# Second attention of a four-layer kernel: the upper half is written last in ScalarE's step, and VectorE widens the lower half first

## What was changed

In each step of the second attention ScalarE writes the upper half of tile s - 1 after it has copied the projections and the mix of tile s - 4, where before it did so ahead of them. VectorE widens the lower half of tile s - 3 ahead of the masked maximum of tile s, where before it did so behind it. No instruction is added or removed.

```diff
--- before.py
+++ after.py
@@ -1107,13 +1107,6 @@
                                                       ACT.Exp, bias=neg_max[:, s, r:r + 1], scale=SCALE1,
                                                       accum_out=row_sum[:, s, r:r + 1])
                         last_row.then_inc(exped, 1)
-                    if has_unit(s - 1, first):
-                        t = s - 1
-                        act.wait_ge(normed, at(h, TILES, t + 1))
-                        if t >= 2 or not first:
-                            act.wait_ge(p_turned[t % 2], at(h, 16 * TILES // 2, 16 * (t // 2)))
-                        act.activation(halves[:, t % 2, 0, :], probs[:, t % 4, :, :].rearrange("p n c -> p (n c)"),
-                                       ACT.Copy).then_inc(upper_done, 1)
                     for what, *which in window_ahead(s, last):
                         {"kv": kv_out, "keys": keys_high, "queries": queries_high}[what](*which)
                     if has_unit(s - 4, first):
@@ -1122,6 +1115,13 @@
                         if t >= 2 or not first:
                             act.wait_ge(projected, at(h, TILES, t - 1))
                         act.activation(by_block(a_hi, t), PV[:, :].rearrange("p (b r c) -> p b r c", b=2, r=REP), ACT.Copy).then_inc(a_hi_done, 1)
+                    if has_unit(s - 1, first):
+                        t = s - 1
+                        act.wait_ge(normed, at(h, TILES, t + 1))
+                        if t >= 2 or not first:
+                            act.wait_ge(p_turned[t % 2], at(h, 16 * TILES // 2, 16 * (t // 2)))
+                        act.activation(halves[:, t % 2, 0, :], probs[:, t % 4, :, :].rearrange("p n c -> p (n c)"),
+                                       ACT.Copy).then_inc(upper_done, 1)
 
             turn(0, first=True)
             with act.Fori(1, HKV - 1) as h:
@@ -1176,8 +1176,6 @@
                     for r in range(1, REP):
                         queries_low(0, r)
                 for s in range(TILES + (WINDOW_LAG if last else 0)):
-                    if s < TILES:
-                        maximum(s)
                     if has_unit(s - 3, first):
                         t = s - 3
                         dve.wait_ge(p_turned[t % 2], at(h, 16 * TILES // 2, 16 * (t // 2 + 1)))
@@ -1185,6 +1183,8 @@
                             dve.wait_ge(mixed, at(h, TILES, t - 1))
                         dve.tensor_scalar(pT_lo[:, t % 2, :, :], turned[:, t % 2, 1, :].rearrange("p (b c) -> p b c", b=2),
                                           1.0 / LIFT, None, ALU.mult).then_inc(pT_lo_done, 1)
+                    if s < TILES:
+                        maximum(s)
                     for what, *which in window_ahead(s, last):
                         {"kv": values_low, "keys": keys_low, "queries": queries_low}[what](*which)
                     if has_unit(s - 4, first):
```

## The program it belongs to

```
scores = jnp.einsum('bhnqd,bhnkd->bhnqk', qb, kb) / jnp.asarray(hd, qb.dtype)
...
scores = jnp.where(valid[None, None], scores, neg)
probs = jax.nn.softmax(scores, axis=-1)
out = jnp.einsum('bhnqk,bhnkd->bhnqd', probs, vb)
...
return attn @ Wo
```

## The kernel as it stood

| | before |
|---|---|
| median of 3 runs | 2259.81 us (2257.65 to 2260.24) |
| profiled execution | 2258.11 us, span 2256.2 us |
| busy, whole span | PE 92%, PEld 84%, DVE 72%, ACT 52%, POOL 27% |
| busy from 1640 to 1720 us of the span, in us of 80 | PE 72.06, DVE 46.26, ACT 47.53, POOL 32.92 |
| busy from 1880 to 1960 us, in us of 80 | PE 70.43, DVE 47.36, ACT 48.23, POOL 35.03 |
| granted TensorE clock in these two stretches | 0.96 and 1.00 of full speed |
| upper half written (L1115), from 1700 to 1950 us | 37 times, one each step |

### Its profile

One profiled execution on the slowest core, in us unless ns is written; L12 is line 12 of the kernel. 1 busy time (PEld: TensorE's weight loads), 2 busy tenths in 40 slices (PEclk: granted clock), 3 DMA queues, 4 the chain that ended last, 5 costly groups with the idle time before them and its releaser, 6 DMA issues. The chain is left out here.

```text
span 2256.2 us, 43816 instructions
## 1 busy us (share of the span) xinstructions
PE 2067.8 (92%) x14416; PEld 1893.0 (84%) x14416; DVE 1624.5 (72%) x3999; ACT 1169.3 (52%) x2944; POOL 617.5 (27%) x903
## 2 busy tenths in 40 slices
PE   7999999999999999999999999994788888887971
PEld 7999999999999999999999999983788888875751
DVE  6787887878778787787877878777455555656924
ACT  4554655546545565565655646543455555563120
POOL 4042140421404314043040330301244434430051
PEclk9999999999999999999999999996899999998996
DMA  2000000000000000000000000000224232325055
GB/s 85 1 9 0 9 9 0 9 0 9 9 0 9 0 9 9 0 9 0 9 9 0 9 0 2 0 7 26 61 56 89 56 82 56 62 51 179 1 155 147
DMA packets 103021, 69.88 MB, mean 31 GB/s; under 512 B 71131, under 2 KB 91355, under 8 KB 102963
## 3 DMA queue, kind: packets, MB, share of 16 engines
q1 hardware_dynamic: 99891, 64.97, 11.3%
q0 software_dynamic: 3072, 4.20, 1.0%
HBM read 33.75 MB, written 10.49 MB: 20 GB/s over the span
## 5 line engine op out<-in xcount | busy, mean ns | idle before, releaser
L393 POOL TENSOR_TENSOR l_rotated<-l_rotated,l_crossed 128x128 f32<-128x128 f32 x512 | 223.5, 460 | 1047.1 <-DVE l_crossed L577 1045.0
L541 ACT ACTIVATE l_pT_hi<-TP 128x512 fp32r<-128x512 f32 (+3 forms) x640 | 320.4, 534 | 289.2 <-PE TP L463 284.5
L616 DVE TENSOR_TENSOR l_pT_lo<-TP,l_pT_hi 128x512 fp32r<-128x512 f32 (+3 forms) x640 | 363.5, 604 | 97.5 <-ACT l_pT_hi L541 96.0
L477 PE MATMUL PV<-l_pT_hi,l_v_hi 128*128 128x256 f32 x1152 | 347.4, 302 | 0.0
L479 PE MATMUL PV<-l_pT_hi,l_v_lo 128*128 128x256 f32 x1152 | 325.7, 283 | 0.0
L478 PE MATMUL PV<-l_pT_lo,l_v_hi 128*128 128x256 f32 x1152 | 325.1, 282 | 0.0
L533 ACT ACTIVATE l_probs<-S,l_neg_max 128x128 f32<-128x128 f32 (+15 forms) x256 | 299.1, 1168 | 28.4 <-DVE l_neg_max L607 25.2
L463 PE MATMUL TP<-ident,l_probs 128*128 128x128 f32 x2176 | 299.3, 273 | 2.4 <-DVE l_qk_lo L591 1.8
L450 PE MATMUL S<-l_qk_hi 128*128 128x512 f32 (+2 forms) x640 | 247.0, 386 | 0.0
L463 PEld LDWEIGHTS TP<-ident,l_probs 128*128 128x128 f32 x2176 | 240.8, 141 | 6.2 <-DVE l_qk_lo L591 6.2
L452 PE MATMUL S<-l_qk_hi,l_qk_lo 128*128 128x512 f32 (+2 forms) x640 | 233.1, 364 | 0.0
(11 more groups left out here) (229 smaller groups left out, 4993.1 us busy)
## 6 DMA issues: line engine op xcount, KB each, us to landing
l_w_raw<-in_wqkv SPq DMA_DIRECT2D x16, 384.0 KB, 3.0
moe_wgu<-in_w_gu SPq DMA_DIRECT2D x16, 352.0 KB
routed<-moe_zeros SPq DMA_DIRECT2D x4, 1024.0 KB, 9.2
moe_y_routed<-routed SPq DMA_DIRECT2D x8, 512.0 KB, 7.7
l_late_hi<-l_v_hi SPq DMA_DIRECT2D x28, 128.0 KB, 2.5
l_late_lo<-l_v_lo SPq DMA_DIRECT2D x28, 128.0 KB, 2.4
moe_wdown<-in_w_down SPq DMA_DIRECT2D x16, 176.0 KB
Y<-in_x SPq DMA_DIRECT2D x4, 512.0 KB, 6.2
```

Of the source, the lines that this page charges most:

```text
L393: last = pool.tensor_tensor(rotated[:, t % 4, :, a, :], rotated[:, t % 4, :, a, :], crossed[:, t % 4, :, 1 - a, :], sign)
L477: pe.matmul(PV[:, 0:2 * P], v_hi[:, k, :], hi, start=(k == 0), stop=False)
L541: act.activation(pT_hi[:, to:to + m, (i % 2) * P:(i % 2 + 1) * P], TP[:, n % 3, 0:m * P].rearrange("p (b c) -> p b c", c=P), ACT.Copy).the ...
L616: dve.tensor_tensor(pT_lo[:, to[0], to[1]], TP[:, n % 3, 0:m * P].rearrange("p (b c) -> p b c", c=P), pT_hi[:, to[0], to[1]].bitcast(F32), ...
```

## Expected

It took the ScalarE-VectorE loop to set the pace alongside TensorE. 23 x 0.52 + 41 x 0.1 = 16 us at most, somewhat under half taken: 6 us, giving 2254 us, range 2244 to 2263.

## On the chip

The kernel now needs 0.74% more time.

The changed kernel takes 2275.73 us (median of 3 runs, 2273.84 to 2277.99) against 2259.81 us before: a ratio of 1.0074, with a 95% interval of 1.0051 to 1.0096. It is 15.9 us slower.

What follows compares the result with a forecast made beforehand.

Steps and rivals of the forecast that it cites:

- The loop: Second attention: ScalarE and VectorE hand one loop back and forth; TensorE's waits on it are about 40 us over 64 steps.
- the widening puts 0.41 us into VectorE's part: Second attention: widening the low half, formerly run during ScalarE's exponentials, adds 0.41 us to VectorE's part of each step.
- the later subtraction: GpSimd's subtraction and the transposing DMA follow the upper half, about 1.6 us later; this should stay hidden.
- what the widening takes fits into the wait for the scores: Where VectorE waits for scores (0.74 us average, 13 of 37 steps), the widening fits and a step gains up to 0.52 us.
- What ScalarE's move gave: The upper half, 0.52 us of ScalarE per step, leaves the loop and sits where ScalarE waits for neg_max.
- What I named as the strongest way to the slower side: Transposed halves come too late for the widening, VectorE stands still: 0.2 us in 64 steps, 13 us, 2272 us; slower 0.14.

## Looking back

### Why the prediction was wrong

**The main cause of the measured outcome.** The widening of the lower half, moved ahead of the maximum, ran into GpSimd's subtraction, which ScalarE's move had made late, and stood still until it ended: with both moves in place its mean duration grew from 0.42 to 0.91 us. With that subtraction cut to 16 columns the changed kernel took 2260.00 us and no longer 2275.73, as long as the kernel before it (2260.05 us), while the same cut took only 2.1 us off the kernel before. So some 14 of the 15.9 us are the hold, if the cut by itself is worth as much in both kernels. The gain of ScalarE's move is missing too, since the widening's own duration, 0.33 us in each of 64 steps, now lies in the loop in which ScalarE and VectorE wait for each other, with holds behind GpSimd's weight splits on top. With the widening moved alone, where the subtraction doesn't hold it, the kernel took 2286.79 us, 26.7 us more than before; with ScalarE's move alone it took 2252.74 us, 7.3 us less. Added to that last kernel, the move of the widening costs 2275.73 - 2252.74 = 23.0 us.

**The loop was read rightly.** I had read from ScalarE's waits for neg_max (2.7 us in each step) and VectorE's few waits for the scores that the two engines set the pace together. The experiment with the widening alone bears it out. Into VectorE's turn went 34.8 us of widening, less 64 x 0.08 = 5.1 us in which it overlaps the instruction ahead of it; holds on the scaling of row_sum and on neg_max changed by 7.8 - 6.6 = 1.2 us, and VectorE's idle time ahead of the scaling of row_sum, nearly all of it waits for the scores, fell by 17.7 - 12.4 = 5.3 us. That is 34.8 - 5.1 + 1.2 - 5.3 = 25.6 us, beside 26.7 us measured.

**The step that failed: the widening puts 0.41 us into VectorE's part.** That number was read where VectorE had just written neg_max. These are the neg_max ahead of that widening and GpSimd's normalisation beside it, in the kernel before:

```profile
1803.80 0.29 DVE L1164 TENSOR_SCALAR l_neg_max<-l_row_max 128x4 f32<-128x4 f32 x1
```

```profile
1803.03 1.04 POOL L930 TENSOR_TENSOR l_probs<-l_probs,l_row_inv 128x512 f32<-128x512 f32 x1 [1.79 <-DVE l_row_inv L1153]
```

The normalisation ends at 1804.07, neg_max, itself held, at 1804.09, and the widening starts at 1804.01. So the old place sheltered the widening: in 61 of 64 steps it started 0.06 us ahead of the end of a GpSimd instruction, behind a neg_max that had waited for that end. Moving the upper half on ScalarE also moves the GpSimd subtraction that waits for it, from the middle of the step to the add to Y, and the widening was moved to just behind that add. The two changes met: the widening put 0.91 us into each step on average and not 0.41, its total going from 26.6 to 58.3 us. The scaling of row_sum went from 18.1 to 26.2 us, and of its 12 long cases ten stand inside a weight split on GpSimd and only two inside the subtraction. I followed the later subtraction only as far as its DMA, asked whether the turned halves would still come in time, and didn't ask which engine the subtraction itself would run beside.

**A second step was mis-sized: what the widening takes fits into the wait for the scores.** I counted on 0.52 us gained in 23 steps and 0.1 us in the others, so on 23 x 0.41 = 9.4 us of widening that would be hidden. With the widening moved alone the waits for the scores fell by 5.3 us only, and in the changed kernel with the subtraction cut by 17.7 - 13.3 = 4.4 us. In the changed kernel itself they fell by 17.7 - 3.7 = 14.0 us, filled by a widening that was held. The sum over the stage there: the widening 58.3 us, less 5.1 us of overlap; row_sum 8.1 us more and neg_max 0.9 us more; the upper half 64 x 0.52 = 33.3 us less; the waits 14.0 us less. That is 58.3 - 5.1 + 8.1 + 0.9 - 33.3 - 14.0 = 14.9 us, beside 15.9 us measured. Such a sum is bookkeeping and no proof: for ScalarE's move alone it gives -33.3 + 6.0 - 0.1 + 8.8 = -18.6 us, beside -7.3 us measured.

**What ScalarE's move gave was mis-sized too.** The upper half's 0.52 us in 64 steps are 33.3 us, and alone it brought 7.3 us. The profile of that kernel names the takers: row_sum is held for 24.1 - 18.1 = 6.0 us more, VectorE waits for the scores for 26.5 - 17.7 = 8.8 us more, in 41 steps, and ScalarE waits for the query projections for 10.8 - 4.7 = 6.1 us more. That is 20.9 us of the 33.3 - 7.3 = 26.0 us that went missing; the rest stays open. TensorE's waits before the mix for a_lo fell from 27.3 to 7.2 us, but 7.4 us of waits for the widened upper half came up in their place.

**What I named as the strongest way to the slower side did not happen.** It was that the turned halves come late and VectorE stands still waiting for them. Ahead of the widening VectorE never sat idle in the changed kernel (0.0 us). It did stand still in the loop, and by much more than the 0.2 us a step that I had priced, but inside the instruction, where no wait list shows it. That the 2272 us which I had put beside it lie close to the measured 2275.73 is chance.

**What stays open.** How much of the 23.0 us is the widening's own duration and how much the hold can't be split exactly: with the subtraction cut the weight splits still hold VectorE, and each us that VectorE is late also fills its waits for the scores. No run has ScalarE's move alone with the subtraction cut, so what the cut itself is worth, 2.1 us, comes from a kernel in which the upper half is written early. And I made no run in which the widening takes another form of instruction beside the full subtraction.

**TensorE's clock moves along, and why stays open.** The same 14416 matmuls were busy for 2067.8 us before, 2075.0 us after the change, 2062.1 us with ScalarE's move alone, 2082.5 us with the widening's alone and 2073.0 us with both moves and the subtraction cut; the granted clock from 1640 to 1960 us was 0.96, 0.94, 0.98, 0.93 and 0.95 of full speed. So 7.2 of the 15.9 us, and 14.7 of the 26.7 us, show up as TensorE's own work taking longer. No run tells whether the waits bring the clock down or something else does.

### What to carry to other kernels

When an instruction is moved on one engine, look up the engine that waits for it, and what a third engine is doing at the new time; two moves that are looked at one by one may put two instructions side by side. In a loop of two engines, work that the other engine's turn hides costs nothing, and work put into the turn itself can cost its full duration in every step, as the widening alone did, unless waits there take it up. If an instruction's mean duration changes though its shape has not, compare its end with the ends of GpSimd's instructions before looking for a wait.

### What the runs showed of the hardware

- A VectorE TENSOR_SCALAR from SBUF to SBUF that meets a running GpSimd TENSOR_TENSOR is held until that instruction ends. On 128x4 it took 0.16 us undisturbed, and up to 1.86 us held (2.37 us with the subtraction cut, beside a weight split), ending 0.02 to 0.03 us behind GpSimd; on 128x512 (float16 to fp32r) it took 0.42 us undisturbed and 0.96 us held, ending 0.28 to 0.29 us behind in all 60 cases of the changed kernel. The profile counts the time that an instruction is held as busy.
- It goes the other way too: GpSimd's normalisation on 128x512 usually took 1.04 us, but 1.29 to 1.30 us in the six steps of the kernel before in which it started 0.01 to 0.02 us behind the start of the widening.
- Not held beside GpSimd: the RECIPROCAL on 128x4 (177 to 180 ns in all 64 cases with ScalarE's move alone, ten of them started inside a weight split), the masked maximum from PSUM and SBUF (258 to 292 ns in the changed kernel), the add to Y with one input in PSUM (414 to 425 ns there).
- The kernel before pays this too: neg_max on 128x4 has a shortest of 172 ns and a median of 292 ns, because the normalisation on GpSimd is usually still running.
